# Expert 0's last rows multiplied into place from SBUF instead of scattered to DRAM and read back

### Which function is being tuned?

```python
capacity = max(1, int(T * CAPACITY_FACTOR / E))      # T = 2048, E = 8: 320
probs_full = jax.nn.softmax(xt @ Wr, axis=-1)
topv, topi = jax.lax.top_k(probs_full, TOPK)         # TOPK = 2
topv = topv / jnp.sum(topv, axis=-1, keepdims=True)
onehot = jax.nn.one_hot(topi, E, dtype=x.dtype)
rank = jnp.cumsum(onehot, axis=0)
keep = (rank <= capacity).astype(x.dtype) * onehot
w = jnp.einsum('tk,tke->te', topv, keep)
h = jax.nn.gelu(jnp.einsum('td,edf->etf', xt, W1) + b1[:, None, :], approximate=False)
y = jnp.einsum('etf,efd->etd', h, W2) + b2[:, None, :]
out = jnp.einsum('te,etd->td', w, y)
```

### What does the change do?

A row of the last batch that goes to expert 0 is no longer waited for through DRAM. For each of the last batch's four row tiles VectorE compares the slot numbers of expert 0 (0 to 639, laid out by column) with each token's position, which gives a 0/1 matrix of 128x640. TensorE multiplies the normalised rows in SBUF by it, and the products add up in banks 6 and 7, where the rows of the earlier batches are turned and added too. Those rows are read as soon as the scatters of batches 0 to 2 have landed. The last batch's scatters to expert 0 go to a zeroed area apart; it is read later, for the token numbers alone, which are added to those of the earlier batches before expert 0's row numbers are set. The gate computation of VectorE and the first weight rounding of ScalarE move. The 25 products that kept TensorE awake ahead of expert 0 are gone, 17 spare products stand in the tail, and expert 1's rows are turned one step later.

```diff
+        def part_of(n, at, size):
+            return whole[n].rearrange("p f n -> p (f n)")[:, at:at + size]
+        apart_slot = part_of("h1_w", 0, SLOTS)
+        apart = [part_of("h1_w", SLOTS, SLOTS), part_of("h1_w", 2 * SLOTS, SLOTS),
+                 part_of("h2_w", 0, SLOTS), part_of("h2_w", SLOTS, SLOTS)]
+        apart_rows = part_of("h2_w", 0, ST * ROWN).rearrange("p (j n) -> p j n", n=ROWN)
+        apart_token = apart_rows[:, :, P]
...
-        xs_dram = nc.dram_tensor("xs_dram", [DUMP + TOPK * NB * SEQ, ROWN], F32, kind="Internal").ap()
+        xs_dram = nc.dram_tensor("xs_dram", [APART + SLOTS, ROWN], F32, kind="Internal").ap()
...
+                    if w == 6:
+                        sp.dma_start(xs_dram[APART:APART + SLOTS, :].rearrange("(p r) n -> p (r n)", p=P),
+                                     zero[:, 0:ST * ROWN]).then_inc(zeroed, 16)
...
                     sp.dma_start(whole[n][:, :], d[n]).then_inc(whole_in[k], 16)
             sp.wait_ge(pv_done, NW * TB)
+            sp.dma_start(apart_slot, d["const"][:, N_CONST:N_CONST + SLOTS]).then_inc(par_in, 16)
             load_weights(0, 0)
             load_weights(1, 1)
             for e in range(E):
                 sp.dma_start(eb2[:, e, :], d["eb2"][e].partition_broadcast(P)).then_inc(eb2_in, 16)
-            sp.wait_ge(scattered, 16 * TOPK * NT)
+            sp.wait_ge(scattered, 16 * TOPK * (NT - TB))
             load_rows(0, 0)
+            sp.wait_ge(last_scattered, 16 * TOPK * TB)
             load_rows(1, 1)
+            sp.wait_ge(xt_full, 3)
+            sp.dma_start(apart_rows, xs_dram[APART:APART + SLOTS, :].rearrange("(p j) n -> p j n", p=P)).then_inc(eb2_in, 16)
             for n in wide[0:2]:
                 load_whole(n, 0)
             load_rows(2, 0)
...
-                        in_=normed(b)[:, n // 2, 0:ROWN], in_offset=None).then_inc(scattered, 16)
+                        in_=normed(b)[:, n // 2, 0:ROWN], in_offset=None).then_inc(
+                            last_scattered if b == NB - 1 else scattered, 16)
...
-                        g.wait_ge(zeroed, 128)
+                        g.wait_ge(zeroed, 144)
-            scatter(NB - 1, range(0, 6))
-            g.sem_inc(nearly_sent, 1)
-            scatter(NB - 1, range(6, 8))
+            scatter(NB - 1, range(0, 8))
...
-                                    slot_base.rearrange("p (a n) -> p a n", a=1).to_broadcast([P, 2, 16]),
+                                    slot_late.rearrange("p (a n) -> p a n", a=1).to_broadcast([P, 2, 16]),
...
                     step(v.tensor_tensor(pos2[:, n4], pos[:, n4], db, ALU.subtract))
                     step(v.tensor_tensor(pos2[:, n4], pos2[:, n4], kb, ALU.mult))
                     v.tensor_tensor(posS[:, b % 2, n4], pos2[:, n4], db, ALU.add).then_inc(pos_last, 1)
+                    step(v.tensor_tensor(pos[:, n4], pos2[:, n4], db, ALU.add))
+                    if not h:
+                        v.wait_ge(par_in, 48)
+                    for t in ts:
+                        for k in range(TOPK):
+                            ins = v.tensor_scalar(
+                                apart[t].rearrange("p (j k q) -> p k j q", j=ST, k=TOPK)[:, k],
+                                apart_slot.rearrange("p (j k q) -> p k j q", j=ST, k=TOPK)[:, k],
+                                pos[:, 2 * t + k:2 * t + k + 1], None, ALU.is_equal)
+                    ins.then_inc(last_free[h], 1)
                 return heads, add, norm, choose, place
...
-            store_rows(0, 0)
-            set_rows(0, 0, 0)
-            v.wait_ge(zeroed, 128)
+            v.wait_ge(zeroed, 144)
             for x in range(E):
                 if x + 1 < E:
                     store_rows(x + 1, 1 - x % 2)
                     low_weights(x + 1, 1 - x % 2)
+                if not x:
+                    v.wait_ge(eb2_in, 16 * (E + 1))
+                    v.wait_ge(xs_in[0], 16)
+                    gates(v.tensor_tensor(apart_token, apart_token, XS[:, 0, :, P], ALU.add))
+                    set_rows(0, 0, 0)
                 if x + 1 < E:
                     add_eb2(x, x % 2, x // 2)
                     set_rows(x + 1, 1 - x % 2, (x + 1) // 2)
...
                     mm = pe.matmul(bank[h][:, c], onesb[:, :], seenb[:, :], start=False, stop=True)
                 mm.then_inc(last_full[h], 1)
+            def spread(t):
+
+                pe.wait_ge(last_free[t // 2], 7)
+                pe.matmul(bank[6], xnL[:, t, :], apart[t][:, 0:4 * P], start=(t == 0), stop=False, skip_group_check=True)
+                return pe.matmul(bank[7][:, 0:P], xnL[:, t, :], apart[t][:, 4 * P:SLOTS], start=(t == 0), stop=(t == TB - 1),
+                                 skip_group_check=True)
+
+            spare = identr[:, :].rearrange("p (a n) -> p a n", a=1).to_broadcast([P, 4, P])
+
+            def fill(n):
+
+                for _ in range(n):
+                    pe.matmul(tiles(bank[3]), identr[:, :], spare, start=True, stop=True)
+
             last_out(0)
             pe.wait_ge(og_last, 1)
             values(NW - 1, 2)
...
             values(NW - 1, 3)
             last_wo(0)
             last_out(1)
+            fill(4)
             last_heads(1)
+            fill(5)
             last_normed(0)
             last_wo(1)
             last_logits(0)
+            fill(8)
             last_ranks(0)
             last_normed(1)
             last_logits(1)
+            spread(0)
             last_ranks(1)
-
-            for h in range(2):
-                pe.wait_ge(last_free[h], 6)
+            spread(1)
+
             pe.wait_ge(tp_free, len(TURNS))
             def turn_rows(x, s, n):
...
                 hidden_products(0)
                 hidden_products(1)
-                if following:
+                if following and x:
                     turn_rows(x + 1, 1 - s, n + s)
                 hidden_products(2)
+                if following and not x:
+                    turn_rows(1, 1, 1)
                 pe.wait_ge(ew_in[s], n * 32)
                 pe.wait_ge(y_done, x + 1)
                 row_products(0)
...
                         row_tile(j, (2, 3))
                     row_tile(ST - 1, range(FF))
-            spare = identr[:, :].rearrange("p (a n) -> p a n", a=1).to_broadcast([P, 4, P])
-
             def stay_awake(n):
                 for _ in range(n):
                     pe.matmul(tiles(bank[0]), identr[:, :], spare, start=True, stop=True)
-            pe.wait_ge(nearly_sent, 1)
-            stay_awake(25)
-            turn_rows(0, 0, 1)
+            pe.wait_ge(xs_in[0], 16)
+            pe.wait_ge(xt_done, 1)
+            for j in range(ST):
+                pe.matmul(bank[6 + j // 4][:, (j % 4) * P:(j % 4 + 1) * P], XS[:, 0, j, 0:P], ident, start=False, stop=False,
+                          skip_group_check=True)
+            spread(2)
+            spread(3).then_inc(xt_full, 1)
             stay_awake(7)
             for x in range(E):
                 expert(x, x % 2, x // 2 + 1, x + 1 < E)
...
+    for k in range(TOPK):
+        for e in range(E):
+            c[:, at + k * E + e] = (e * SLOTS if e else APART) + k * CAP - 1
+    at += 16
...
-    return c
+    by_column = (np.arange(ST)[:, None] + ST * i[None, :]).reshape(1, SLOTS) + APART
+    return np.concatenate([c, np.broadcast_to(by_column, (P, SLOTS))], axis=1).astype(np.float32)
```

More of the change, by code:

```diff
@@ L41 @@
 OFF = [sum(SEQ - i * P for i in range(j)) for j in range(TB + 1)]
-N_CONST = 3 * P + 16 + 2 * NT + 8 + E * ST + ST + 3
+N_CONST = 3 * P + 16 + 2 * NT + 8 + 16 + E * ST + ST + 3
 ROWN = P + 1
 SPILL = TOPK * NB * SEQ
+APART = DUMP + TOPK * NB * SEQ
 LAST_BANK = (4, 5, 6, 7, 0)
@@ L137, in build @@
         iota8 = const[:, 3 * P + 16 + 2 * NT:3 * P + 24 + 2 * NT]
+        slot_late = const[:, 3 * P + 24 + 2 * NT:3 * P + 40 + 2 * NT]
         spill_row = const[:, N_CONST - 3 - ST - E * ST:N_CONST - 3 - ST]
@@ L330, in build @@
         oh_done, ex_done, pos_done = sem("oh_done"), sem("ex_done"), sem("pos_done")
-        zeroed, scattered = sem("zeroed"), sem("scattered")
+        zeroed, scattered, last_scattered = sem("zeroed"), sem("scattered"), sem("last_scattered")
         ew_in = [sem(f"ew_in{s}") for s in range(2)]
@@ L344, in build @@
         w_high, w_low = sem("w_high"), sem("w_low")
-        nearly_sent = sem("nearly_sent")
         lC = sem("lC")
@@ L687, in _ @@
         def _(act):
-            act.dma_start(const[:, :], d["const"]).then_inc(par_in, 16)
+            act.dma_start(const[:, :], d["const"][:, 0:N_CONST]).then_inc(par_in, 16)
             act.dma_start(cols[:, :], d["cols"]).then_inc(par_in, 16)
@@ L834, in _, with round_weights @@
             take_last(0, 4, xn2T)
+            def round_weights(x):
+                act.wait_ge(ew_in[x % 2], 32 * (x // 2 + 1))
+                act.activation(W1H[:, 0, :], W1[:, x % 2, :], ACT.Copy).then_inc(ew_high, 1)
+            round_weights(0)
             take_last(1, 4, xn2T)
@@ L846, in split_square @@
```

(22 more changed lines are left out.)

### What does the profiler show before the change?

How to read it: one execution, slowest core, us unless ns; L and a number is a source line. 1 busy time by engine, 2 the same in 40 slices (tenths; PEclk the granted TensorE clock), 3 DMA queues, 4 the chain that set the end, 5 groups by cost and what they waited for, 6 DMA issues and landing times.

```text
span 628.0 us, 9501 instructions
## 1 busy us (share of the span) xinstructions
PE 566.8 (90%) x3421; PEld 443.6 (71%) x3421; DVE 405.6 (65%) x981; ACT 329.9 (53%) x582; POOL 178.0 (28%) x196
## 2 busy tenths in 40 slices
PE   8899999999998379999386979999999999998987
PEld 3566666666754259999364857787878977896876
DVE  6788789889884522654179878965589556852430
ACT  5766665665666116666145356634475256543451
POOL 6113132451643633656530241014101040001100
PEclk9999999999999679999889889999999999998999
DMA  4475631432200444672220000000000000000000
GB/s 137 157 280 188 244 108 47 150 112 76 77 25 2 139 137 158 220 252 79 74 70 10 26 0 2 0 1 1 1 18 1 1 1 18 1 1 1 17 1 17
DMA packets 31966, 44.69 MB, mean 71 GB/s; under 512 B 4272, under 2 KB 18096, under 8 KB 31664
## 3 DMA queue, kind: packets, MB, share of 16 engines
q1 hardware_dynamic: 29328, 39.05, 19.2%
q0 software_dynamic: 2304, 4.74, 2.1%
q10 hardware_dynamic: 288, 0.30, 0.2%
HBM read 25.16 MB, written 18.91 MB: 70 GB/s over the span
## 4 chain that ended last, share of the span: by engine, by line
PE 70%; DVE 10%; ACT 8%; issue 6%; POOL 4%; DMA 1%; DVEq 0%; ACTq 0%; POOLq 0%; SPq 0%
PE ps L2086 7%; PE ps L1728 6%; PE ps L1744 5%; PE ps L1756 5%; PE ps L2012 5%; PE ps L2108 5%; PE ps L2109 4%; PE ps L2185 4%; PE ps L2189 4%; PE ps L2186 4%; PE ps L2112 4%; PE ps L2102 2%; DVE pm L1126 2%; PE ps L1731 2%; POOL xs_dram L581 1%
## 5 line engine op out<-in xcount | busy, mean ns | idle before, releaser
L1126 DVE TENSOR_REDUCE pm<-ps 128x4 f32<-128x512 f32 x160 | 103.4, 685 | 21.6 <-PE ps L1728 13.2
L724 ACT ACTIVATE PT<-ps 128x384 f32<-128x384 f32 (+1 forms) x192 | 91.7, 526 | 32.6 <-PE ps L1744 29.6
L595 POOL TENSOR_SCALAR_AFFINE_SELECT PT<-PT 128x512 f32<-128x512 f32 x64 | 39.9, 636 | 120.5 <-ACT PT L724 120.5
L1728 PE MATMUL ps<-KP,QS 128*128 128x512 f32 x160 | 67.8, 436 | 4.2 <-DVE pm L1126 2.7
L1744 PE MATMUL ps<-QM,KP 128*128 128x512 f32 (+3 forms) x256 | 65.4, 329 | 2.6 <-ACT PT L724 2.6
L1744 PEld LDWEIGHTS ps<-QM,KP 128*128 128x128 f32 x256 | 42.7, 189 | 20.9 <-ACT PT L724 13.3
L634 POOL DMA_INDIRECT ytok_dram<-zero,rowS x40 | 42.3, 1057 | 40.0 <-DVE rowS L1413 29.9
L570 POOL TENSOR_TENSOR rstd<-veps,mhalf 128x4 f32<-128x4 f32 x11 | 12.7, 1153 | 111.6 <-DVE veps L1037 110.8
L1527 DVE TENSOR_TENSOR_SCAN zero<-decay,OG 128x512 f32<-128x512 f32 x32 | 42.0, 1313 | 1.1
L1756 PE MATMUL ps<-PT,V 128*32 128x128 f32 (+3 forms) x512 | 41.5, 439 | 0.0
L1728 PEld LDWEIGHTS ps<-KP,QS 128*128 128x128 f32 x160 | 29.9, 188 | 15.3 <-DVE pm L1126 7.5
(11 more groups left out here) (319 smaller groups left out, 1385.6 us busy)
## 6 DMA issues: line engine op xcount, KB each, us to landing
qk_dram<-HL SPq DMA_DIRECT2D x8, 512.0 KB, 4.1
W<-in_eW SPq DMA_DIRECT2D x16, 256.0 KB, 3.6
QS<-qk_dram SPq DMA_DIRECT2D x15, 256.0 KB, 2.7
KP<-qk_dram SPq DMA_DIRECT2D x60, 64.0 KB, 2.7
xs_dram<-zero SPq DMA_DIRECT2D x4, 645.0 KB, 4.0
XS<-xs_dram SPq DMA_DIRECT2D x8, 322.5 KB, 3.0
qk_dram<-HL SPq DMA_DIRECT2D x8, 256.0 KB, 4.4
ytok_dram<-zero SPq DMA_DIRECT2D x4, 512.0 KB, 4.8
```

The costliest lines, as they stand in the source:

```text
L595: g.affine_select(out=diag, in_=diag, pattern=[[0, 4], [1, P]], compare_op=ALU.is_ge, fill=0.0, base=0, channel_multiplier=-1).then_inc(se ...
L724: act.activation(PT[:, i, a:z], bank[ROWB + n % KEYB][:, 0:z - a], ACT.Exp, scale=float(DK) ** -0.5).then_inc(exp_done, 1)
L1126: v.tensor_reduce(pm[:, t, k, :], bank[n % ROWB].rearrange("p (i n) -> p i n", n=P), AXX, ALU.max).then_inc(row_free[n % ROWB], 1)
L1728: mm = pe.matmul(to, QS[:, G % 2, t * P:(t + 1) * P], KP[:, G % 3, k, :, :].rearrange("p i n -> p (i n)"), start=True, stop=t != k)
```

### How fast was the old version?

| what | us |
|---|---|
| median of 3 runs | 630.96 (628.87 to 631.67) |
| the profiled execution | 629.7, span 628.0 |
| PE busy | 566.8 (90%) |
| PEld busy | 443.6 (71%) |
| DVE busy | 405.6 (65%) |
| ACT busy | 329.9 (53%) |
| POOL busy | 178.0 (28%) |

### What was expected?

It took a chain between attention and expert 0, not an engine's throughput, to bound the kernel. Its terms, 4.1 - 0.5 - 0.6 + 0.5 = 3.5 us gained, led to 627.4 us, range 624.4 to 630.6.

### Did it help?

Change in run time: -0.4%.

The changed kernel takes 626.87 us (median of 12 runs, 625.59 to 628.46) against 629.27 us for the kernel before, timed beside it (12 runs, 627.52 to 631.67). The ratio is 0.996, with a 95% interval of 0.9945 to 0.9975. That is 2.4 us gained; the interval allows about 1.6 to 3.5 us.

What follows compares the result with a forecast made beforehand.

Steps and rivals of the forecast that it cites:

- The largest chance, 0.55: Whole kernel: faster by over 0.5%, chance 0.55; within 0.5% had 0.38 and slower 0.07.
- What was on the path: Between attention and expert 0: a chain through the scatters' end and row read-back bounds the kernel, not an engine's throughput.
- The start of expert 0: Expert 0's first product: at 229.8 us instead of 233.91, some 4.1 us earlier.
- positions of the last two row tiles ready: Tail, second half: positions come at 222.6 us, pushed back 1.0 us by the first half's compares.
- from there to the end of their four compares: VectorE ahead of expert 0: 1.8 us for four compares plus 0.2 us for one more step, ending at 224.6.
- from there to the end of the last product with a 0/1 matrix: TensorE ahead of expert 0: the two remaining spreads take at most 2.2 us, bank full at 226.8.
- from there to expert 0's first product: TensorE ahead of expert 0: seven fillers take 3.0 us, longer than the two splitting steps; expert 0 starts at 229.8.
- the push (1.0 us): VectorE in the tail: the first half's compares push the second half back by 1.0 us.
- credited the spare products elsewhere with 0.5 us: Tail: the 17 spare products may hold the clock up and return 0.5 us.
- The seven filler products ahead of expert 0: TensorE ahead of expert 0: seven fillers of 512 columns at 1.2 GHz take 3.0 us, against 1.87 at full clock.
- The 0.5 us taken off for a slow expert 0: Expert 0: loses about 0.5 us to the clock.
- What the experts give back: Expert 2's rows: late row numbers delay their load to near 241.6 us, TensorE wants them at 241; 0.6 us lost.

### Why was the prediction right on the whole and wrong in its sizes?

The prediction said 3.5 us faster, 627.4 us in a range of 624.4 to 630.6. The kernel takes 626.87 us where the kernel before, timed beside it, takes 629.27: 2.4 us gained, ratio 0.996 (0.9945 to 0.9975). The 627.4 us were counted down from 630.96 us, the first three runs of the kernel before; from 629.27 us the same gain gives 625.8. So the time came nearer than the gain did. The largest chance, 0.55, stood on a gain of over 0.5%; the gain is 0.4%, and the interval reaches to both sides of 0.5%.

**The main cause.** Expert 0 no longer waits for the last scatters and for reading their rows back. Its first product starts at 227.72 instead of 233.91 us. With the read of expert 0's rows put back behind the last scatters, and all else of the change kept, the kernel took 635.0 us, 6.5 us more than the kernel before, where the changed kernel takes 2.4 us less. By the trace, 2.75 us of it are the new products and turning steps, which then stand behind the read. With the 17 spare products alone added to the kernel before, it took 628.73 against 628.51 us, ratio 1.0013 (0.9994 to 1.0032). So the early read is needed for the gain and the spare products alone do not make it. Whether they add to it is open: without them the change gave 628.11 us, ratio 0.9991 (0.997 to 1.0011), in which no gain is resolved, while the one trace of that kernel was level with the changed one at the last scan.

**What was on the path.** Right. The prediction named the scatters' end and the read-back, not TensorE's throughput. In the kernel before, GpSimd issued the last scatter at 226.25 us, SyncE asked for the rows at 228.56, and they were turned at 231.37. By the Trainium skill, DMA: Bandwidth & Descriptors, section "Anatomy of one DMA — SWDGE (gpsimd) path", a DMA from GpSimd has a fixed cost of about 2.0 us, most of it the wait for the write to be confirmed. The trace agrees on the size: 2.29 us before and 2.27 us after from the last scatter's issue to its landing.

**The start of expert 0: 4.1 us earlier predicted, 6.2 us measured.** Step by step, in us:

| step | predicted | measured |
|---|---|---|
| positions of the last two row tiles ready | 222.6 | 221.70 |
| from there to the end of their four compares | 2.0 | 1.51 |
| from there to the end of the last product with a 0/1 matrix | 2.2 | 2.73 |
| from there to expert 0's first product | 3.0 | 1.78 |
| expert 0's first product | 229.8 | 227.72 |

- The positions. That the compares of the first two row tiles push them back was right. Counted from GpSimd's last masking steps they come at 19.42 us in the kernel before, at 20.23 with the change but without the spare products, at 18.15 with the spare products alone, and at 19.55 with both. The prediction had the push (1.0 us) here and credited the spare products elsewhere with 0.5 us.
- The compares. Four take 1.40 us, not 1.8.
- The products with the 0/1 matrices, here called spread products. The 2.2 us were meant for half clock, and two errors cancelled: two row tiles at half clock would take about 4.5 us (2.27 us for one, measured), but the clock was full and they took 1.08 us each; the turned rows held the first of them up by 0.4 us. That this term came near is luck.
- The seven filler products ahead of expert 0. They were taken at half clock, 3.0 us. They take 1.86 us, the splitting steps beside them end as late, and the granted clock is 1.00 from 225 us on. This is the largest miss, 1.2 of the 2.1 us.

The 0.5 us taken off for a slow expert 0 did not come either: its products run at full clock. From 217.5 us the spread products of the first two row tiles, the turned rows and the spread products of the last two keep TensorE busy without a break, and the clock is full again before the last of them, without the 25 warm-up products that were taken out. It came back in the same way without the 17 spare products (0.76 in 220 to 225 us, 1.00 from 225 on). The Trainium skill, TensorE: Matmul & The Clock Gate, section "Part 1: The HAM clock gate", says that the gate follows how busy the array has lately been; the windows agree, 0.50 in the sparse stretch of 210 to 225 us before, and 1.00 in 210 to 215 us with the spare products in it.

**What the experts give back: 0.6 us predicted, 2.1 us measured.** The mechanism named was there. Expert 2's rows can be asked for only when expert 0's row numbers are set, and that now happens late: request at 236.96 us, rows turned at 239.84, TensorE idle for 0.60 us. What held the row numbers was not the second read, which SyncE asked for at 228.95 us, but their place in VectorE's program, behind the splits of expert 1's rows and weights. With the row numbers set ahead of the weight split, the request went out 2.1 us earlier and the idle time was gone. But two waits were missed:

- Expert 1's rows still need the last scatter. They are asked for at 228.57 us, when it has landed, and turned at 231.36. TensorE, now ahead of them, stands for 0.47 us before it can turn them, and expert 0 lasts 9.51 us instead of 8.55. The other half microsecond is not put down to one wait. The lead is 5.23 us at expert 1. Whoever starts expert 0 6 us earlier meets the same scatter one expert later.
- Expert 3's weights: ScalarE waited 1.44 us for their load, and TensorE started at 255.72 us, 0.6 us later than the pace of the experts before it. The kernel before had the same kind of wait an expert later (1.57 us of ScalarE's time at 267.34), and the changed kernel has it once more ahead of expert 5 (1.41 us at 271.91). So this term comes and goes; at expert 5 the lead stands at 4.1 us.

**Behind the experts: nothing predicted, about 1.5 us lost.** The lead falls from 3.95 us at the first scan of the gated attention to 2.41 us at the last. The products there are the same in both kernels. The trace has two gaps in VectorE's own stream in the changed kernel, 0.46 us at 323.55 and 0.50 us at 495.47, in which it waited for no other engine. They lie 256 recorded instructions apart, and within a microsecond behind each one packet of an instruction queue moves on the DMA engines. Four one-column copies added to VectorE's program, far ahead in idle time, took both gaps away and shortened the stretch from first to last scan from 234.31 to 233.07 us. So where an instruction stands in VectorE's program matters here, and the change had put two costly places on the path; that these are the loads of its next instructions is inferred from the spacing and the packets. The saving was shown in the trace alone: the kernel with the four copies took 626.58 us, not separable from 626.87. And the shift is not simply the count of eleven added operations: eleven copies added to the kernel before caused no gap and took no time (628.95 us, ratio 0.9996). What else moves the places no run separates. The Trainium skill, Runtime: NRT & Kernel Launch, section "Instruction fetch mechanics", says that instructions are refilled in blocks of 256 and that crossing a boundary is mostly hidden. The spacing agrees (256 recorded); the two gaps were not hidden, and here the measurement decides.

**The sum.** 6.2 us at expert 0, less 2.1 us among the experts, less 0.2 us up to the first scan, less 1.5 us behind it: 2.4 us. The forecast was 4.1 us at expert 0, less 0.5 for the clock, less 0.6 among the experts, plus 0.5 from the spare products. It came near because an undersized gain met undersized losses, not because each step held; that part is luck.

### What carries over to other kernels?

When a wait is cut at the head of a pipelined stage, look at what each of the next stages waits for: the same scatter, the same buffer, the same index, one step later. Here a 6.2 us head start shrank to 4.1 us over a few experts. Real work that must be done anyway served as the warm-up here, as it stood close together, so price what follows at the clock that it leaves behind. And when a lead melts in code that was not touched, align the two traces by the same instruction and look for idle time whose releaser is the engine's own previous instruction.

### What had not been expected of the hardware

- VectorE stood still for 0.46 and 0.50 us twice in unchanged code, 256 recorded instructions apart, and four tiny instructions far ahead in the program moved that off the path (scan stretch 234.31 to 233.07 us).
- Turning five row tiles as plain float32 products takes ten passes (1.41 us at 222.37) where the transpose form takes five (0.77 us at 231.37 before, 0.76 us at 231.36 after).
